# Last batch: self output projection, x1 norm, context projection and turned x1 placed inside the cross half of the same iteration

## The diff under test

`early(i)` is true for iteration 15 alone. There the self output projection moves from positions 10 to 15 to positions 5 to 8 of the cross half, the second half of the residual sum and the x1 norm follow in the same half, and kx and x1t of iteration 16 come at positions 9 to 15. The fills of iteration 16 that did this work are left out. On GpSimd the split of the context into high and low parts (`split_context`) moves, for this iteration, from behind `widen(i, "cross", 1)` to ahead of `widen(i, "cross", 0)`. `widen` spreads the reciprocal sums of one group of four heads. The code for all other iterations is the same.

```diff
...
     return parts(i)[next(u[1] for u in FILLS if u[0] == name)]
+def early(i):
+    return isinstance(i, int) and i == B - 1
...
                 have = parts(i)
-                if p in (0, 1) and have["prep"]:
+                if p in (0, 1) and have["prep"] and not early(i - 1):
                     if p == 0:
...
                     value_projection(i - 1, 1, (p,))
-                if p in (4, 5) and have["prep"]:
+                if p in (4, 5) and have["prep"] and not early(i - 1):
                     if p == 4:
...
                         projection(i, "k1", ((0, 1), (2, 3))[p - 8])
-                if have["wo"]:
+                if early(i):
+                    if p == 5:
+                        pe.wait_ge(normed, heads_before(i, "self", HG) + G)
+                    if p in (5, 6, 7, 8):
+                        out_projection(i, f"wo{(p - 5) // 2}", "self", (p - 5) // 2, ((0, 1), (2, 3))[(p - 5) % 2])
+                    if p == 9:
+                        pe.wait_ge(ctx_split, i + 1)
+                    if p in (9, 10):
+                        head_projection(i + 1, f"kx{p - 9}", bdqk, p - 9)
+                    if p == 13:
+                        pe.wait_ge(done["x1"], (i + 1) * TT)
+                    if p in (13, 14):
+                        transpose_chunks(i + 1, f"x1t{p - 13}", x1, p - 13)
+                elif have["wo"]:
                     if p == 10:
...
                 have = parts(i)
-                if p == 0 and has_use(i - 1, "wo1"):
+                if p == 0 and has_use(i - 1, "wo1") and not early(i - 1):
                     add_x1(i - 1, 1)
...
                     ln_stats("x1", x1, i - 1, 1)
-                if p in (1, 2) and have["prep"]:
+                if p in (1, 2) and have["prep"] and not early(i - 1):
                     low_pair(i, "kx", p - 1, kp)
-                if p == 2 and has_use(i - 1, "wo1"):
+                if p == 2 and has_use(i - 1, "wo1") and not early(i - 1):
                     for t in range(TT):
...
                     convert_mask(i, p // 4)
-                if p in (5, 6) and have["prep"]:
+                if p in (5, 6) and have["prep"] and not early(i - 1):
                     low_pair(i, "x1t", p - 5, xt)
...
                     ln_apply("y", xln, i + 2, p - 11)
-                if p == 13 and have["wo"]:
+                if early(i):
+                    if p == 7:
+                        dve.wait_ge(ld_xres, 16 * (i + 1))
+                    if p in (7, 9):
+                        add_x1(i, (p - 7) // 2)
+                        was_emptied(dve, i, f"wo{(p - 7) // 2}")
+                        ln_stats("x1", x1, i, (p - 7) // 2)
+                    if p in (10, 11):
+                        low_pair(i + 1, "kx", p - 10, kp)
+                    if p == 12:
+                        for t in range(TT):
+                            ln_apply("x1", x1, i, t)
+                    if p in (14, 15):
+                        low_pair(i + 1, "x1t", p - 14, xt)
+                if p == 13 and have["wo"] and not early(i):
                     dve.wait_ge(ld_xres, 16 * (i + 1))
                     add_x1(i, 0)
-                if p == 14 and have["wo"]:
+                if p == 14 and have["wo"] and not early(i):
                     was_emptied(dve, i, "wo0")
...
                 have = parts(i)
-                if p in (1, 2) and have["prep"]:
+                if p in (1, 2) and have["prep"] and not early(i - 1):
                     if p == 1 and has_use(i - 1, "k1"):
...
                     whole(i - 1, "v1", v["self"][:, 1, :], bank("v1")[:, :])
-                if p in (5, 6) and have["prep"]:
+                if p in (5, 6) and have["prep"] and not early(i - 1):
                     if p == 5:
...
                     fuse_cross()
+                if early(i):
+                    if p in (10, 11):
+                        if p == 10:
+                            all_stacked(act, "cross", i)
+                        high_part(i + 1, f"kx{p - 10}", pair(kp[0], p - 10))
+                    if p in (14, 15):
+                        if p == 14:
+                            filled(act, i + 1, "kx1")
+                        high_part(i + 1, f"x1t{p - 14}", pair(xt[0], p - 14))
                 if p == 0 and have["post"]:
...
+            def split_context(i):
+                have = parts(i)
+                hold(pool, ld_ctx, 16 * (i + 1))
+                filled(pool, i, "k1")
+                if have["prep"] and not have["qkv"]:
+                    all_stacked(pool, "cross", i)
+                nc.gpsimd.tensor_copy(xt[0][:, :, :], ctxt[:, :, :]).then_inc(ctx_high, 1)
+                hold(pool, ctx_high, i + 1)
+                nc.gpsimd.tensor_tensor(xt[1][:, :, :], ctxt[:, :, :], xt[0][:, :, :].bitcast(F32),
+                                        ALU.subtract).then_inc(ctx_split, 1)
             def body(i):
...
                     widen(i - 1, "cross", G - 1)
-                if has_use(i - 1, "wo1"):
+                if has_use(i - 1, "wo1") and not early(i - 1):
                     ln_root("x1", i - 1)
...
                     last.then_inc(x1res_done, 1)
+                if early(i):
+                    split_context(i)
                 if have["cross"]:
...
                     widen(i, "cross", 1)
-                if have["wo"]:
-                    hold(pool, ld_ctx, 16 * (i + 1))
-                    filled(pool, i, "k1")
-                    if have["prep"] and not have["qkv"]:
-                        all_stacked(pool, "cross", i)
-                    nc.gpsimd.tensor_copy(xt[0][:, :, :], ctxt[:, :, :]).then_inc(ctx_high, 1)
-                    hold(pool, ctx_high, i + 1)
-                    nc.gpsimd.tensor_tensor(xt[1][:, :, :], ctxt[:, :, :], xt[0][:, :, :].bitcast(F32),
-                                            ALU.subtract).then_inc(ctx_split, 1)
+                if early(i):
+                    ln_root("x1", i)
+                elif have["wo"]:
+                    split_context(i)
                 if have["cross"]:
...
```

## The program it belongs to

```python
x1 = layernorm(x + self_attn(x))            # pre-norm, causal; adds its own x: 2*x + attn @ wo
x2 = layernorm(x1 + cross_attn(ctx, ctx, x1, mask))   # q from x1, k and v from ctx
out = layernorm(x2 + moe(x2))               # 8 experts, each takes its top 512 tokens of 4096
```

## Baseline

| what | value |
|---|---|
| time, median of 3 runs | 2112.86 us (2112.03 to 2113.81) |
| profiled execution: its time / its span | 2108.79 us / 2107.1 us |
| PE, DVE, ACT, POOL busy, share of the span | 91%, 62%, 52%, 19% |
| 1156 to 1161 us: PE, DVE, ACT busy of 5.00 us | 4.46, 4.46, 4.22; granted clock 1.00 |
| 1161 to 1166 us | 4.79, 4.58, 4.32; 1.00 |
| 1166 to 1171 us | 5.00, 2.54, 2.16; 1.00 |
| 1171 to 1176 us | 4.91, 4.00, 1.88; 1.00 |
| 1176 to 1181 us | 2.72, 3.63, 1.45; 0.98 |
| 1181 to 1186 us | 4.70, 2.16, 1.17; 0.68 |
| `ctxt` load of batch 15, from issue to landing | 6.7 us |

### Its profile

How to read it: one execution, slowest core, us unless ns; L and a number is a source line. 1 busy time by engine, 2 the same in 40 slices (tenths; PEclk the granted TensorE clock), 3 DMA queues, 4 the chain that set the end, 5 groups by cost and what they waited for, 6 DMA issues and landing times. The chain is left out here.

```text
span 2107.1 us, 41930 instructions
## 1 busy us (share of the span) xinstructions
PE 1907.7 (91%) x12543; PEld 1442.6 (68%) x12543; DVE 1310.2 (62%) x4030; ACT 1098.9 (52%) x3113; POOL 397.1 (19%) x486
## 2 busy tenths in 40 slices
PE   4889999999999999999999741799999999999995
PEld 3676777677667767766776521687888878787884
DVE  2567777777777777777767668445344443535366
ACT  2576666666656766666676430344434343444441
POOL 1112122122212221221221130001102111111143
PEclk8999999999999999999999875899999999999998
DMA  7456665756665666657566430124143332324184
GB/s 206 111 143 151 166 166 140 172 140 164 153 159 150 152 155 158 164 150 163 140 158 166 103 127 20 61 99 146 66 139 124 120 125 100 105 100 144 64 280 180
DMA packets 103997, 291.22 MB, mean 138 GB/s; under 512 B 22336, under 2 KB 28608, under 8 KB 95296
## 3 DMA queue, kind: packets, MB, share of 16 engines
q1 hardware_dynamic: 96640, 272.06, 47.7%
q0 software_dynamic: 7232, 17.83, 3.2%
HBM read 122.03 MB, written 33.55 MB: 74 GB/s over the span
## 5 line engine op out<-in xcount | busy, mean ns | idle before, releaser
L838 ACT ACTIVATE pr<-head,nmax 128x256 f32<-128x256 f32 (+1 forms) x1024 | 452.5, 456 | 180.7 <-DVE nmax L657 178.6
L420 PE MATMUL head<-ident,pr 128*128 128x128 f32 x1792 | 288.0, 278 | 42.7 <-ACT pr L838 42.2
L1557 ACT ACTIVATE h<-h,b1t 128x512 f32<-128x512 f32 x128 | 88.1, 688 | 401.1 <-PE h L1313 399.3
L1444 DVE TENSOR_TENSOR h_lo<-h,h_hi 128x512 fp32r<-128x512 f32 x128 | 88.7, 693 | 329.0 <-ACT h_hi L1561 329.0
L666 DVE COPY pt<-head 128x512 f32<-128x512 f32 (+1 forms) x288 | 184.6, 641 | 119.4 <-PE outT L436 118.1
L420 PEld LDWEIGHTS head<-ident,pr 128*128 128x128 f32 x1792 | 203.6, 140 | 67.3 <-ACT pr L838 64.4
L657 DVE CUSTOM_DVE_ANT_0 head<-head,maskb 128x256 f32<-128x256 f32 x512 | 206.5, 445 | 27.4 <-PE head L407 26.3
L838 ACT ACTIVATION_READ_ACCUMULATOR pr<-head,nmax 128x1 f32 x1024 | 215.8, 211 | 0.0
L1283 PE MATMUL y<-w_hi,h_hi 128*128 128x512 f32 x512 | 205.6, 402 | 0.5
L657 DVE CUSTOM_DVE_ANT_0 head<-head,causal 128x128 f32<-128x128 f32 (+1 forms) x512 | 172.2, 378 | 51.3 <-PE head L407 35.8
L1313 PE MATMUL h<-fxt_hi,w_hi 128*128 128x512 f32 x512 | 199.9, 390 | 1.4 <-DVE fxt_lo L1433 1.4
(11 more groups left out here) (224 smaller groups left out, 3988.1 us busy)
## 6 DMA issues: line engine op xcount, KB each, us to landing
w1raw<-in_w SPq DMA_DIRECT2D x32, 1024.0 KB, 5.7
w2raw<-in_w SPq DMA_DIRECT2D x32, 1024.0 KB, 4.8
qs_self<-qp_hi SPq DMA_DIRECT2D x128, 128.0 KB, 2.4
qs_self<-qp_lo SPq DMA_DIRECT2D x128, 128.0 KB, 2.4
ks_self<-kp_hi SPq DMA_DIRECT2D x128, 128.0 KB, 2.4
ks_self<-kp_lo SPq DMA_DIRECT2D x128, 128.0 KB, 2.4
ks_cross<-kp_hi SPq DMA_DIRECT2D x128, 128.0 KB, 2.4
ks_cross<-kp_lo SPq DMA_DIRECT2D x128, 128.0 KB, 2.4
```

Of the source, the lines that this page charges most:

```text
L420: last = nc.tensor.transpose(hb[h % HG][:, col:col + P], pr[h % 2][:, t * T + k * P:t * T + (k + 1) * P], ident[:])
L838: last = nc.scalar.activation(pr[h % 2][:, t * T:t * T + w], hb[h % HG][:, t * T:t * T + w], ACT.Exp, scale=-1.0, bias=nmax[:, h, t:t + 1] ...
L1444: nc.vector.tensor_tensor(hp[f % 2][1][:], h[:, :], hp[f % 2][0][:].bitcast(F32), ALU.subtract).then_inc(h_split, 1)
L1557: nc.scalar.activation(h[:, :], hps[f % 2][:, :], ACT.Gelu_apprx_tanh, bias=b1t[:, e, f:f + 1]).then_inc(gelu, 1)
```

## Forecast, written ahead of the run

It took PE, then the serial preparation ending in 32 stacking DMAs, as the bound. Costs of 5.5, 1.5 and 1 (about 8 us) against 3.6 gained put first scores some 4.5 us later: 2117.4 us, range 2111.5 to 2120.5.

## Measured

Run time stayed within half a per cent, up by 0.40%.

| | before | changed |
|---|---|---|
| median, 6 runs each | 2112.61 us (2108.91 to 2114.28) | 2120.88 us (2117.42 to 2124.11) |
| ratio | | 1.0040, 95% interval 1.0027 to 1.0053 |
| profiled execution: time / span | 2108.79 / 2107.1 us | 2117.42 / 2115.7 us |
| mean granted clock | 0.966 | 0.964 |

A forecast was written before the change was run, and what follows sets the result against it.

The forecast's parts named there:

- The wait for the context moves the first spread by 5.5 us: Iteration 15's cross half: GpSimd's widening waits for the context load, PE's spread moves from 1157.64 to about 1163, stall 5.5 us.
- The clock falls behind the wait, 1 us: PE behind the stall in iteration 15's cross half: its clock may fall as at 1181 to 1186 us, about 1 us.
- kx and x1t cost 1.5 us net: Behind the spread: about 3 us more on PE, less 1.9 of projection, and 3.8 on DVE; estimated 1.5 us net.
- The half ends about 8 us later: 5.5, 1.5 and 1: End of iteration 15's cross half: stall 5.5, kx and x1t 1.5 and clock 1 make it about 8 us later.
- The stacking starts 3.6 us sooner relative to the half's end: Behind the last head: conversion directly follows the reciprocal, first stacking DMA at about 1176.8 instead of 1180.42, 3.6 us earlier.
- First scores some 4.5 us later: Next cross half: half about 8 us later, stacking 3.6 us sooner, so first scores some 4.5 us later, the rest unchanged.
- The other side, faster by 2.5 us if the wait is absorbed: Context lands earlier or heads in flight absorb the stall; half grows 1 us, 2.5 us gained, 2110.4 us; no separate chance.

## Looking back

### Why the direction was right and the size was not

The forecast was 2117.4 us, slower by about 4.5 us, with a range up to 2120.5; the change measured 2120.88 us, ratio 1.0040 (1.0027 to 1.0053), about 8.4 us slower. In the two traces the stretch from the first transposes of iteration 15's cross half (batch 14) to the first cross scores of iteration 16 (batch 15, the last) grew by 7.8 us, from 46.8 to 54.6.

**Main cause.** GpSimd's context split was put ahead of the widening of the first head group's reciprocal sums. The widening therefore waited for a 512 KB load, and PE, whose stream runs in order, idled 3.35 us before the matmuls that spread the widened sums. With the split moved behind that widening and all else of the change kept, the stretch fell from 54.6 to 49.0 us and the ratio from 1.0040 to 1.0022. With the order alone changed in the kernel before, the stretch grew from 46.8 to 53.2 us and the time by the ratio 1.0035 (1.0022 to 1.0048). The forecast had this cause. What it lacked is the second one, in the point on the half's end.

Point by point ("the half" is the cross half of iteration 15, from the transposes of position 0 to those of position 15):

- *The wait for the context moves the first spread by 5.5 us.* Right: measured from position 0, the spread came after 14.56 us instead of 9.60, 4.96 us later. The forecast had 4.2 us from the load's landing to the spread; cast, subtraction, widening and spread followed in 3.9. But the sum took the 5.5 us, and 1 us more for the clock, as added length of the half. Putting the split behind the first widening, with all else kept, took only 5.2 us off the half, the clock included. The sum had 1.3 us too much here, which hid a part of what it lacked.
- *The clock falls behind the wait, 1 us.* It fell, to 0.66 on average between 1161 and 1166 us, where a quarter of the projection took 3.47 instead of 1.88 us. With extra matmuls in the wait the clock stayed up there and position 10 came 1.8 us sooner, but the clock fell later in that execution, the stretch was only 0.6 us shorter and the time no better (ratio 1.0047, 1.0030 to 1.0064). The forecast's 1 us lies between the two; what the first fall alone costs at the end stays open.
- *kx and x1t cost 1.5 us net.* The number came out, by a sum that didn't. It was about 3 us of matmuls, less the 1.9 us of projection that had already run ahead of the spread, with something for DVE. Leaving kx and x1t in the next iteration, with the projection early in both kernels, made the half 1.5 us shorter: that is their cost without any credit, and with PE's clock down to 0.56 for 3.9 us in the kernel without them. The match is partly luck.
- *The half ends about 8 us later: 5.5, 1.5 and 1.* This is the step that failed. The sum had no term for packing the output projection into positions 5 to 8 or for the residual sums and the norm behind it. The half ended 10.9 us later (37.2 us instead of 26.3). The sum treated the projection as work that only changes place, and even credited the quarter that runs early. Moved alone in the kernel before, the projection delayed position 10 by 5.4 us and gave back only 3.1, because the last five heads then run at the pace of their chain through DVE and ACT (7.6 us, with PE idle up to 1.78 us at a time, waiting for exponentials). That is 2.3 us. With residual sums and norm early as well, the last five took 9.5 us, another 1.9. Of these, 1.2 arise at full clock, from DVE's residual sum and statistics ahead of a head's maxima; for the rest DVE's work and a lower clock aren't separated. These two are 4.2 us that the sum lacked, and the 10.9 is: 2.3 packing, 1.9 residual sums and norm, 1.5 kx and x1t, 5.2 the order on GpSimd (clock within it).
- *The stacking starts 3.6 us sooner relative to the half's end.* Right: the first stacking DMA came 2.61 us behind position 15's transposes instead of 6.05, 3.4 us less. The first scores then followed 14.8 us behind that DMA instead of 14.4.
- *First scores some 4.5 us later.* They came 7.8 us later: 10.9 - 3.4 + 0.4, with rounding.
- *The other side, faster by 2.5 us if the wait is absorbed.* It isn't absorbed, and without the wait the change still doesn't win: with the split behind the first widening the kernel is slower than before, ratio 1.0022 (1.0013 to 1.0031). The gain of 3.4 us in front of the stacking is smaller than the 5.6 us by which the half grows even then.

What isn't settled: the times exceed what the stretch explains by 0.6 us for the change itself, and by up to 2.7 for its variants (with the split behind the widening, for instance, 4.6 us by the ratio and 2.2 in the trace). Most of this lies within the intervals of the ratios. The expert phase, from its first expert matmul to the end, took 774.6 us in the profiled execution of the kernel before and 774.9 to 777.8 in the six others (776.6 in the changed kernel), whose code is the same there. The traces show where most of that lies: in the two shortest the phase's first matmuls run at full clock (1.00 over the first 4 us), and the second matrix product starts after 6.4 us; in the five others they run at 0.50 to 0.54, and it starts after 8.1 to 8.4 us. One of the two shortest is a variant of the change, with projection and norm early and kx and x1t late. So some 2 us of the difference are the clock at that place, and no run tells whether the change has a part in it.

### What to carry to other kernels

Before moving an operation forward in an engine's stream, ask what it waits for and what stands behind it: here a wait for a load that lands 6 us after its issue was put in front of a 0.4 us copy that the fullest engine needed. When filler work is moved between positions of a pipelined loop, don't count the engine's total but, position by position, the larger of that engine's own work and the chain of the others. Here work packed into four positions pushed back what followed by 5.4 us, and the freed positions gave back 3.1, since they can't run faster than the chain of the other engines. And a saving in front of a row of DMAs (3.4 us here) has to be weighed against what lengthens the stage that feeds it.

### What the runs showed of the hardware

- TensorE's clock fell behind a wait of 3.35 us to a mean of 0.66 over the next 5 us, with the same amount of projection work at 3.47 and at 1.88 us, a ratio of 1.85. The Trainium skill, page "TensorE: Matmul & The Clock Gate", Part 1, says that the gate has two states, 1.2 and 2.4 GHz, and that the lower one follows idleness; the trace agrees: the mean of 0.66 is a mixture of the two, and with GpSimd's order alone changed, transposes behind a wait of 4.58 us took 1.06 us for four instead of 0.60, and the clock was 0.53 over the 6 us behind that wait.
- Short idle times were followed by a fall of the clock in one execution and not in another. With extra matmuls in the wait the clock stood at 1.00 from 1171 to 1176 us, with PE idle 0.81, 0.49 and 1.03 us in turn in front of the fall, and was 0.51 from 1176 to 1181. The changed kernel and the one with the split behind the first widening have the same three idle times, to 0.01 us, and kept 1.00 from 1171 to 1186. With projection and norm early and kx and x1t late, the clock fell to 0.56 over 3.9 us behind a single idle time of 1.96 us. So the idle times alone don't tell in these traces whether the clock falls.
